# A transformer block on eight cores: the 1 KB transfers of the negated row maxima are issued from ScalarE's queue instead of SyncE's

## The chip, the cores and the metric

The kernel runs on all 8 cores of one Trainium2 chip (cores 0 to 3 on one die, 4 to 7 on the other). Every core runs the same program on its own data, with no exchange between cores. The metric is the device time of one execution in microseconds, which is that of the slowest core.

A core has five engines with an instruction stream each: TensorE (matrix products; its weight loads are shown apart from its products, and overlap them), VectorE, ScalarE, GpSimd and SyncE. In the rows they are PE and PEld, DVE, ACT, POOL and SP. Each takes its instructions in order. SyncE computes nothing: it waits on semaphores and issues transfers. Transfers from any issuing engine are carried out by the core's 16 DMA engines.

## What is computed

A pre-normalised block: causal attention with 32 heads of 16 dimensions and rotary positions, and then a linear layer with routed low-rank experts.

```python
def _L0_attn_ref(x, wq, wk, wv, wo):
    q = (x @ wq).reshape(b, s, H, HD)
    k = (x @ wk).reshape(b, s, H, HD)
    v = (x @ wv).reshape(b, s, H, HD)
    ...
    scores = jnp.einsum('bqhd,bkhd->bhqk', q, k) * scale
    scores = jnp.where(causal[None, None], scores, jnp.finfo(scores.dtype).min)
    probs = jax.nn.softmax(scores, axis=-1)
    out = jnp.einsum('bhqk,bkhd->bqhd', probs, v).reshape(b, s, d)
    return out @ wo
...
x = x + _L0_attn_ref(_layernorm(x, axis=-1), L0_attn_wq, L0_attn_wk, L0_attn_wv, L0_attn_wo)
x = x + _L0_ffn_ref(_layernorm(x, axis=-1), ...)
return x
```

The input has 2 sequences of 1024 tokens of width 512. Four cores share a sequence: each computes the keys and values of all 1024 tokens, and the output for its own 256 queries.

## The kernel before, in words

The order of the work is written out by hand. A long string, PLAN, lists some 700 steps, such as `M 3 4 0` or `exp 2 1`. Every engine walks through the whole list and emits the steps that are its own, so the place of a step in the list is its place in its engine's stream. Engines meet through semaphores alone, and an instruction that waits holds back all that stands behind it on its engine.

The heads are worked off in 8 groups of 4 (g = 0 to 7). Each group goes through the same chain:

1. `M g i a` (TensorE, lines 1015 and 1018) makes a coarse product of queries and keys, and `reduce g i a` (VectorE, lines 816 to 821) takes the negated maximum of each row from it, into `neg_max`.
2. `rows g` (TensorE, line 1024) transposes these maxima, and `round g` on VectorE (line 829) copies them, 8 rows of 128, into `max_rows`.
3. `round g` on the issuing engine (`load_rows`, line 508) sends `max_rows` into one row of each half of `query_stack`, with four transfers of 1 KB. It waits first for VectorE's copy (`shared_read`) and, from g = 3 on, for the products of group g - 3, which used the same of the three stacks. The transfers raise `rows_loaded`.
4. `load g` (SyncE, lines 491 and 493) brings the group's keys and queries, split into a high and a low part, from DRAM into `key_stack` and `query_stack`, with eight transfers. It waits for the stores of those parts to land (`low K` and `low Q`, lines 467 and 469, also on SyncE) and for the products of group g - 3.
5. `S g u` (TensorE, lines 1042 and 1050; 11 units u of up to 512 columns) multiplies the stacks. The row of negated maxima makes each score come out with its maximum subtracted. The first unit of a group, `S g 0`, waits for all of `load g` and for all four transfers of `round g`.
6. `exp g u` (ScalarE, line 678) takes the exponential into `probs`, and `PV g b` (TensorE, line 1075) multiplies by the values.

The scores of a unit go into one of three banks in turn, so each `S` waits for the exponential of the unit three before it (line 1037, `exp_done`). ScalarE also reads the projections out of PSUM (`read`, line 646), makes the high parts (`high`, line 659), copies values (`copy V`, line 667) and outputs (`O`, line 687), and rounds the weights of the last stage (`WT`, line 710). GpSimd makes the low parts (line 576).

In SyncE's stream, the steps `round 0` and `round 1` stand directly behind `load 0`, then `low K 1 1`, `load 1`, `low Q 1 0` and `load 2`. `round 5` stands behind the transfers of the last stage's weights and ahead of `low K 3 0` and `low K 3 1`; `round 6` stands behind `load 6` and ahead of `load 7`.

Of the kernel before, what the change touches and what calls it, by code (L numbers as in the profile page):

```python
# [20 lines left out]
F32 = mybir.dt.float32  # L21
# [16 lines left out]
NB = S // P  # L38
OWN = P // PER_BATCH
# [6 lines left out]
SROWS = SLOTS * HD + 1  # L46
HALF = P // 2
STACKS = 3
# [146 lines left out]
def preln_block(nc, x, wq, wk, wv, wo, w_base_t, b_base, a_t, router_t, b_stack, cos_t, sin_t, consts, out):  # L195
# [18 lines left out]
    read_by_dve = [s for s in shared if s[0] in ("rows", "SEL")]  # L214

    batch_columns = [sum(unit_columns(u) for u in range(len(UNITS)) if UNITS[u][0] == b) for b in range(len(BATCHES))]
    NU = len(UNITS)

    with ExitStack() as ctx:
        def sb(name, shape, dt=F32):  # L220
            return ctx.enter_context(nc.sbuf_tensor(name, shape, dt))

        def sem(name):
            return ctx.enter_context(nc.semaphore(name))
# [8 lines left out]
        query_stack = sb("query_stack", [P, STACKS, 2, 2, NQ], F32R)  # L233
# [11 lines left out]
        max_rows = sb("max_rows", [NB, 2, P], F32R)  # L245
# [98 lines left out]
        rows_loaded = [sem(f"rows_loaded{s}") for s in range(STACKS)]  # L344
        max_filled, max_read, max_ready = sem("max_filled"), sem("max_read"), sem("max_ready")
        shared_filled, shared_read = sem("shared_filled"), sem("shared_read")
        scores_ready, exp_done, pv_done, out_copied = sem("scores_ready"), sem("exp_done"), sem("pv_done"), sem("out_copied")
# [85 lines left out]
        def _(sp):  # L433
# [26 lines left out]
            def store_parts(kind, d, c):  # L460

                r = turn_of[kind, d, c]
                n = width(kind)
                dst = (k_parts[d, :, :, :, c * CHUNK:(c + 1) * CHUNK] if kind == "K" else q_parts[d])
                sp.wait_ge(high_ready, r + 1)
                done = high_stored[d] if kind == "K" else qhigh_stored[d]
                sp.dma_start(dst[:, 0], high_of(kind, d, c).bitcast(F32)).then_inc(done, 16)
                sp.wait_ge(low_ready, r + 1)
                sp.dma_start(dst[:, 1], low[:, r % 2, 0:n].bitcast(F32)).then_inc(low_stored[r % 2], 16)
# [23 lines left out]
                        sp.dma_start(dst[row:row + HD].bitcast(F32), heads[:, single].rearrange("h d t -> d h t")).then_inc(  # L493
                            stack_loaded[s], 16)

            def load_rows(g):

                s = g % STACKS
                sp.wait_ge(shared_read, read_by_dve.index(("rows", g)) + 1)
                if g >= STACKS:  # L500

                    sp.wait_ge(scores_ready, NU * (g - STACKS + 1))
                for half in range(2):
                    row = HALF * half + SROWS - 1
                    for hh in range(2):
                        src = max_rows[0:NB, g % 2, (2 * half + hh) * OWN:(2 * half + hh + 1) * OWN]
                        dst = query_stack[row:row + 1, s, hh, half].rearrange("p (i q) -> p i q", i=NB)
                        sp.dma_start(dst.bitcast(F32), src.bitcast(F32)).then_inc(rows_loaded[s], 16)  # L508

            for step in plan:  # L510
                if step[0] == "low":
                    store_parts(*step[1:])
                elif step[0] == "load":
                    load_stacks(step[1])
                elif step[0] == "round":
                    load_rows(step[1])
                elif step[0] == "end weights":

                    sp.wait_ge(proj_ready, len(rope_items))
                    sp.wait_ge(v_ready, NB)  # L520
                    sp.dma_start(end_weights[0][1], wo.rearrange("(k p) n -> p k n", p=P)).then_inc(end_loaded[0], 16)
                    sp.dma_start(end_weights[1][1], w_base_t.rearrange("(k p) n -> p k n", p=P)).then_inc(end_loaded[1], 16)
                    sp.dma_start(end_weights[2][1][:, :, 0:ER], a_t.rearrange("(k p) n -> p k n", p=P)).then_inc(end_loaded[2], 16)
                    sp.dma_start(end_weights[2][1][:, :, ER:ER + E], router_t.rearrange("(k p) n -> p k n", p=P)).then_inc(end_loaded[2], 16)
                    sp.dma_start(end_weights[3][1], b_stack).then_inc(end_loaded[3], 16)
                    sp.dma_start(bias[:], b_base.partition_broadcast(P)).then_inc(rest_loaded, 16)
                    for t in range(QT):
                        for j in range(P // OWN):
                            row = (t * (P // OWN) + j) * P
                            sp.dma_start(x_own[j * OWN:(j + 1) * OWN, t], x[row:row + OWN]).then_inc(rest_loaded, 16)  # L530
# [91 lines left out]
        def _(act):  # L622
# [5 lines left out]
            def normalise(k):  # L628


                act.wait_ge(rstd_ready, 2 * (k + 1))
                t = k * SMALL_TILES
                nc.scalar.activation(x_in[:, t], x_in[:, t], ACT.Identity, bias=shift[:, t:t + 1], scale=rstd[:, t:t + 1]).then_inc(xn_ready[0], 1)  # L633
# [47 lines left out]
            def copy_output(step):  # L681
# [4 lines left out]
                    act.wait_ge(shared_filled, filled("SEL", (g - OUTS) // 2, 0, QT))  # L686
                nc.scalar.copy(out_raw[:, g % OUTS, cols], ps[:, O_BANK[g], cols]).then_inc(out_copied, 1)

            for step in plan:
                if step[0] == "norm even":  # L690
                    normalise(step[1])
                elif step[0] == "T high":
                    high_x(step[1])
# [537 lines left out]
```

## Time and profile before

| | |
|---|---|
| median of 3 runs | 201.25 us (199.09 to 202.13) |
| the profiled execution | 202.11 us |
| its span on the slowest core (core 3) | 200.3 us |
| spans of the eight cores | 193.1, 197.5, 192.3, 200.3, 192.3, 197.5, 191.3, 198.1 us |
| ScalarE busy, slowest core | 83.8 us (42%) |
| VectorE busy, slowest core | 127.0 us (63%) |

The span goes from the first to the last instruction of a core; the time of the execution is 1.8 us longer than the longest span. A clock of 1.0 in the rows is TensorE's full level of 2.4 GHz, and 0.5 is 1.2 GHz; a number between is the mean of a stretch with both.

### The profile page before, as it was taken

The numbers are of one execution on the slowest core, as the hardware profiler recorded it, in microseconds if no ns is written. First come the engines' busy times: TensorE is split into PE (matmuls) and PEld (weight loads), VectorE is DVE, ScalarE is ACT, GpSimd is POOL, SyncE is SP. The second block draws the span as 40 slices with busy tenths as digits, with TensorE's granted clock in tenths as the row PEclk, the third lists the DMA queues.
The fourth block names the chain that finished last, engine by engine and source line by source line (L and its number), as shares of the span: only waits on it lengthen the run. The fifth ranks groups of instructions, "written<-read, shape, count | busy, mean of one in ns | idle before, by whom it ended". The sixth has DMA issues, their size and how long they took to land.

```text
span 200.3 us, 3600 instructions; the slowest of 8 cores (191.3 to 200.3 us)
## 1 busy us (share of the span) xinstructions
PE 181.4 (91%) x1311; PEld 130.9 (65%) x1311; DVE 127.0 (63%) x284; ACT 83.8 (42%) x176; POOL 73.1 (37%) x78
## 2 busy tenths in 40 slices
PE   7448999997999999999889999799999999997893
PEld 2136888764776777768667766567676776875671
DVE  7399269898777672479739988545337722047663
ACT  2066653320352521443525645357196565641110
POOL 8475696454465010035033200095062044102240
PEclk9955699997999999999979999955589999998799
DMA  5999923235810087299745769995489900000002
GB/s 127 247 280 340 286 86 90 78 103 110 160 29 0 11 198 108 63 167 154 134 153 130 105 134 116 281 333 136 150 139 144 115 1 3 0 3 2 0 0 105
DMA packets 15265, 24.14 MB, mean 121 GB/s; under 512 B 2704, under 2 KB 7952, under 8 KB 15248
## 3 DMA queue, kind: packets, MB, share of 16 engines
q1 hardware_dynamic: 15248, 23.92, 52.9%
q8 instruction: 10, 0.16, 0.4%
q14 instruction: 7, 0.06, 0.1%
HBM read 18.11 MB, written 5.77 MB: 119 GB/s over the span
## 4 chain that ended last, share of the span: by engine, by line
PE 68%; DVE 14%; DMA 7%; SPq 4%; issue 4%; ACT 1%; DVEq 0%
PE ps L963 19%; PE ps L1042 12%; PE ps L1015 11%; PE ps L1075 9%; DMA v_all<-x 4%; DMA query_stack<-q_parts 3%; PE ps L1102 3%; PE ps L1090 3%; PE ps L1050 3%; PE ps L1018 2%; DVE small L749 2%; PE ps L972 2%; DVE swapped L781 1%; DVE swapped L773 1%; SPq L508 1%
## 5 line engine op out<-in xcount | busy, mean ns | idle before, releaser
L678 ACT ACTIVATE probs<-ps 128x384 f32<-128x384 f32 (+3 forms) x88 | 43.3, 522 | 43.7 <-PE ps L1050 27.1
L818 DVE TENSOR_REDUCE max_parts<-ps 128x1 f32<-128x512 f32 x64 | 36.5, 584 | 22.0 <-PE ps L1018 11.0
L1042 PE MATMUL ps<-query_stack,key_stack 113*128 113x512 f32 (+7 forms) x128 | 38.2, 378 | 3.4 <-issue 3.3
L1015 PE MATMUL ps<-k_high,q_diag 128*128 128x512 f32 (+2 forms) x96 | 38.7, 438 | 1.7 <-DVE max_parts L818 1.4
L963 PE MATMUL ps<-xT,w_hl 128*128 128x512 f32 (+1 forms) x144 | 36.3, 387 | 0.0
L1042 PEld LDWEIGHTS ps<-query_stack,key_stack 113*128 113x128 f32 x128 | 25.0, 215 | 6.1 <-issue 4.4
L963 PE MATMUL ps<-w_hl,xT 128*128 128x512 f32 x96 | 27.3, 414 | 0.0
L963 PEld LDWEIGHTS ps<-xT,w_hl 128*128 128x128 f32 x144 | 25.1, 202 | 3.2
L1015 PEld LDWEIGHTS ps<-k_high,q_diag 128*128 128x128 f32 x96 | 20.6, 216 | 8.4 <-DVE max_parts L818 2.9
L568 POOL TENSOR_TENSOR rot<-rot,tables 128x512 f32<-128x512 f32 (+1 forms) x9 | 10.9, 1207 | 33.1 <-DVE swapped L773 33.1
L1075 PE MATMUL ps<-probs,v_all 128*32 128x96 f32 (+7 forms) x512 | 22.6, 310 | 0.0
L816 DVE TENSOR_REDUCE neg_max<-ps 128x1 f32<-128x128 f32 (+3 forms) x32 | 15.0, 484 | 8.0 <-PE ps L1018 7.6
L1050 PE MATMUL ps<-ident_q,mask_k 128*128 128x64 bf16 (+1 forms) x96 | 20.1, 223 | 0.0
L963 PEld LDWEIGHTS ps<-w_hl,xT 128*128 128x128 f32 x96 | 18.0, 199 | 3.1
L838 DVE RECIPROCAL rec<-ps 128x128 f32<-128x128 f32 x8 | 7.5, 945 | 14.8 <-PE ps L1090 14.8
L1050 PEld LDWEIGHTS ps<-ident_q,mask_k 128*128 128x128 bf16 x96 | 9.3, 104 | 10.9 <-issue 6.7
L1075 PEld LDWEIGHTS ps<-probs,v_all 128*32 128x32 f32 x512 | 13.0, 115 | 5.1 <-issue 1.4
L1018 PE MATMUL ps<-mask_q,ident_b 128*128 128x128 bf16 x64 | 15.8, 247 | 0.0
L576 POOL TENSOR_TENSOR low<-rot,k_high 128x512 fp32r<-128x512 f32 x8 | 10.7, 1338 | 12.1 <-DMA q_parts<-low 6.1
L646 ACT COPY rot<-ps 128x512 f32<-128x512 f32 (+1 forms) x12 | 6.2, 517 | 19.6 <-PE ps L963 19.5
L972 PE MATMUL ps<-cst,v_all 128*128 128x128 f32 x32 | 7.7, 405 | 6.4 <-ACT v_all L633 5.5
L561 POOL TENSOR_TENSOR w_hl<-v_all,w_hl 128x512 fp32r<-128x512 f32 x8 | 10.2, 1288 | 7.2 <-ACT w_hl L626 7.2
(100 smaller groups left out, 235.8 us busy)
## 6 DMA issues: line engine op xcount, KB each, us to landing
key_stack<-k_parts SPq DMA_DIRECT2D x16, 256.0 KB, 5.3
v_all<-x SPq DMA_DIRECT2D x4, 512.0 KB, 8.1
k_parts<-k_high SPq DMA_DIRECT2D x8, 256.0 KB
k_parts<-low SPq DMA_DIRECT2D x8, 256.0 KB
key_stack<-k_parts SPq DMA_DIRECT2D x16, 128.0 KB, 5.6
probs<-wv SPq DMA_DIRECT2D x1, 1024.0 KB, 12.9
query_stack<-q_parts SPq DMA_DIRECT2D x16, 64.0 KB, 5.6
raw_end<-wo SPq DMA_DIRECT2D x1, 1024.0 KB, 7.0
```

Source lines behind the costliest of these rows:

```text
L568: nc.gpsimd.tensor_tensor(blocks(mine, kind), blocks(mine, kind), table(0, kind, c), ALU.mult).then_inc(cos_done, 1)
L576: nc.gpsimd.tensor_tensor(low[:, r % 2, 0:n], rot[:, r % 2, 0:n], high_of(kind, d, c).bitcast(F32), ALU.subtract).then_inc(low_ready, 1)
L678: nc.scalar.activation(probs_of[b % 2][:, probs_at(u):probs_at(u) + cols], score_bank(g, u)[:, 0:cols], ACT.Exp, scale=SCALE).then_inc(exp ...
L816: nc.vector.tensor_reduce(neg_max[:, g, i:i + 1], src, AX.X, ALU.max, negate=True).then_inc(max_read, 1)
L818: nc.vector.tensor_reduce(max_parts[:, i - NB // 2, a:a + 1], src, AX.X, ALU.max).then_inc(max_read, 1)
L963: done = mm(out_ap, stationary(a), moving(b), start=first and p == 0, stop=last_of_group and p == 2)
L972: last = tr(ps[:, T_BANK[t % 2], kt * P:(kt + 1) * P], x_in[:, t, kt * P:(kt + 1) * P], ident)
L1015: last = mm(bank, q_diag[:, g % 2, i].rearrange("p h q -> p (h q)"), k_high[:, g // 2 % 2, a * CHUNK:a * CHUNK + n], start=True, stop=not ...
L1018: last = mm(bank[:, n - P:n], ident_b[:], mask_q[:], start=False, stop=True)
L1042: mm(bank[:, at:at + cols], key_stack[rows, s, pair, j * P:(j + 1) * P], query_stack[rows, s, pair, :, j * OWN:NQ], start=at == 0, stop=Fa ...
L1050: last = mm(bank[:, at:at + cols].rearrange("p (h q) -> p h q", h=heads)[:, :, 0:OWN], mask_k[:], ident_q[:, 0:heads], start=False, stop=j ...
L1075: last = mm(ps[2 * HD * h:2 * HD * (h + 1), O_BANK[g], j * OWN:NQ], v_all[:, j, g * GH + h], probs_of[b % 2][:, at:at + w], start=j == 0, ...
```

## The change

The function `load_rows` leaves SyncE's block and stands, with the same waits and the same four transfers, in ScalarE's block. The list of steps is unchanged, so `round g` now stands in ScalarE's stream at its place in the list.

```diff
@@ SyncE's block
-            def load_rows(g):
-
-                s = g % STACKS
-                sp.wait_ge(shared_read, read_by_dve.index(("rows", g)) + 1)
-                if g >= STACKS:
-
-                    sp.wait_ge(scores_ready, NU * (g - STACKS + 1))
-                for half in range(2):
-                    row = HALF * half + SROWS - 1
-                    for hh in range(2):
-                        src = max_rows[0:NB, g % 2, (2 * half + hh) * OWN:(2 * half + hh + 1) * OWN]
-                        dst = query_stack[row:row + 1, s, hh, half].rearrange("p (i q) -> p i q", i=NB)
-                        sp.dma_start(dst.bitcast(F32), src.bitcast(F32)).then_inc(rows_loaded[s], 16)
...
-                elif step[0] == "round":
-                    load_rows(step[1])
@@ ScalarE's block
+            def load_rows(g):
+
+                s = g % STACKS
+                act.wait_ge(shared_read, read_by_dve.index(("rows", g)) + 1)
+                if g >= STACKS:
+
+                    act.wait_ge(scores_ready, NU * (g - STACKS + 1))
+                for half in range(2):
...
+                        nc.scalar.dma_start(dst.bitcast(F32), src.bitcast(F32)).then_inc(rows_loaded[s], 16)
...
-                if step[0] == "norm even":
+                if step[0] == "round":
+                    load_rows(step[1])
+                elif step[0] == "norm even":
```

The streams of TensorE, VectorE and GpSimd are the same in both kernels. Two engines differ.

SyncE before, from the end of `load 0` to `load 1`. The eight transfers of `max_rows` are `round 0` and `round 1`; the stores into `k_parts` behind them are `low K 1 1`.

```order
L491 DMA query_stack<-q_parts 32x2x256
L493 DMA query_stack<-q_parts 16x2x256
L508 DMA query_stack<-max_rows 1x8x32 x8
L467 DMA k_parts<-k_high 8x16x512
L469 DMA k_parts<-low 8x16x512
L491 DMA key_stack<-k_parts 32x2x1024
```

SyncE now, at the same place:

```order
L491 DMA query_stack<-q_parts 32x2x256
L493 DMA query_stack<-q_parts 16x2x256
L467 DMA k_parts<-k_high 8x16x512
L469 DMA k_parts<-low 8x16x512
L491 DMA key_stack<-k_parts 32x2x1024
```

The eight row transfers are gone from here; the stores and `load 1` stand directly behind `load 0`. The line numbers of this block are the same in both kernels.

ScalarE before, around the start of group 0's exponentials: two weight roundings, the copy of value tile 4, the exponentials of units 0 and 1, and the copy of value tile 5.

```order
L626 CAST w_hl<-v_all 128x4x128 x2
L667 COPY v_all<-ps 128x32x16
L678 ACTIVATE probs<-ps 128x512 x2
L667 COPY v_all<-ps 128x32x16
L678 ACTIVATE probs<-ps 128x448 x2
```

ScalarE now, at the same place (lines from here on are 16 smaller than before: 662 is the exponential, 685 the row transfer):

```order
L610 CAST w_hl<-v_all 128x4x128 x2
L685 DMA query_stack<-max_rows 1x8x32 x4
L651 COPY v_all<-ps 128x32x16
L662 ACTIVATE probs<-ps 128x512
L685 DMA query_stack<-max_rows 1x8x32 x4
L662 ACTIVATE probs<-ps 128x512
L651 COPY v_all<-ps 128x32x16
L662 ACTIVATE probs<-ps 128x448 x2
```

`round 0` now stands ahead of the copy of value tile 4, and `round 1` between the exponentials of units 0 and 1.

ScalarE before, in the last third: the last exponentials of group 5, with the rounding of `ar_hl` among them, and the first four of group 6 (two of 512 columns, two of 448).

```order
L678 ACTIVATE probs<-ps 128x320 x2
L710 CAST ar_hl<-raw_end 128x544
L678 ACTIVATE probs<-ps 128x512
L678 ACTIVATE probs<-ps 128x384 x2
L678 ACTIVATE probs<-ps 128x512 x2
L678 ACTIVATE probs<-ps 128x448 x2
L687 COPY out_raw<-ps 128x256
```

ScalarE now, at the same place:

```order
L662 ACTIVATE probs<-ps 128x320 x2
L710 CAST ar_hl<-raw_end 128x544
L662 ACTIVATE probs<-ps 128x512
L662 ACTIVATE probs<-ps 128x384 x2
L685 DMA query_stack<-max_rows 1x8x32 x4
L662 ACTIVATE probs<-ps 128x512 x2
L662 ACTIVATE probs<-ps 128x448 x2
L671 COPY out_raw<-ps 128x256
```

`round 7` now stands directly ahead of group 6's first exponential. In the same way `round 2` now stands behind `read K 2 0` and ahead of `exp 1 4`, `round 4` ahead of `exp 3 0`, `round 5` ahead of `exp 4 0`, and `round 6` between `WT 4` and `WT 5`, with the casts `WT 5` to `WT 7` and `exp 5 0` behind it.

## Rows read from the trace of the kernel before

**Rows 1.** All cores: span, mean granted TensorE clock.

```profile
core 0: 193.1 us, clock 0.954
...
core 3: 200.3 us, clock 0.898
```

**Rows 2.** Page of core 3: busy TensorE; its granted clock in 40 slices (tenths).

```profile
PE 181.4 (91%) x1311; PEld 130.9 (65%) x1311; DVE 127.0 (63%) x284; ACT 83.8 (42%) x176; POOL 73.1 (37%) x78
...
PEclk9955699997999999999979999955589999998799
```

**Rows 3.** Core 0, whom TensorE waited for: total us, times, longest us.

```profile
PE ps L1042 <- issue: 4.5, 3, 3.5
```

**Rows 4.** Core 0, weight loads in time (start, us): first units of groups 1, 3, 4, 6; in brackets the idle time before.

```profile
79.15 0.19 PEld L1042 LDWEIGHTS ps<-query_stack,key_stack 113*128 113x128 f32 x1 [0.49 <-DMA query_stack<-q_parts]
...
111.45 0.19 PEld L1042 LDWEIGHTS ps<-query_stack,key_stack 113*128 113x128 f32 x1 [0.62 <-issue]
...
122.69 0.19 PEld L1042 LDWEIGHTS ps<-query_stack,key_stack 113*128 113x128 f32 x1 [0.59 <-issue]
...
149.44 0.29 PEld L1042 LDWEIGHTS ps<-query_stack,key_stack 113*128 113x128 f32 x1 [3.60 <-issue]
...
152.00 0.08 PEld L1024 LDWEIGHTS ps<-cst,neg_max 128*8 128x8 f32 x1
```

**Rows 5.** Core 0, a stretch: its length, busy us (x instructions) of engines, clock, DMA share.

```profile
150.00:155.00 5.00, 5.00 (x31) 3.59 (x31) 0.28 (x1) 2.54 (x5) 0.00 (x0) 0.52 0.67 101
```

**Rows 6.** Core 0, SyncE in time: rounds 0 and 1, load 1, round 6.

```profile
53.88 12.42 SPq L508 DMA_DIRECT2D query_stack<-max_rows  x8
...
68.30 1.24 SPq L493 DMA_DIRECT2D key_stack<-k_parts  x1
...
71.92 0.43 SPq L493 DMA_DIRECT2D query_stack<-q_parts  x1
...
143.57 2.71 SPq L508 DMA_DIRECT2D query_stack<-max_rows  x4
```

**Rows 7.** Core 0, instructions on max_rows: ns min/median/max, first and last start.

```profile
L508 SPq DMA_DIRECT2D query_stack<-max_rows x32: 625/629/695, 53.9 to 154.8; - x32
```

**Rows 8.** Core 0, VectorE in time: copies of rounds 1, 2, 6 and 7.

```profile
63.35 0.28 DVE L829 CAST max_rows<-ps 8x128 fp32r<-8x128 f32 x1
...
88.76 0.27 DVE L829 CAST max_rows<-ps 8x128 fp32r<-8x128 f32 x1
...
135.44 0.28 DVE L829 CAST max_rows<-ps 8x128 fp32r<-8x128 f32 x1
...
152.47 0.28 DVE L829 CAST max_rows<-ps 8x128 fp32r<-8x128 f32 x1 [5.57 <-PE ps L1024]
```

**Rows 9.** Core 0, ScalarE in time: around rounds 1, 2 and 6.

```profile
61.51 0.60 ACT L678 ACTIVATE probs<-ps 128x512 f32<-128x512 f32 x1 [3.13 <-PE ps L1050]
62.58 0.60 ACT L678 ACTIVATE probs<-ps 128x512 f32<-128x512 f32 x1 [0.47 <-PE ps L1050]
...
84.94 0.49 ACT L678 ACTIVATE probs<-ps 128x384 f32<-128x384 f32 x1
89.29 0.59 ACT L646 COPY rot<-ps 128x512 f32<-128x512 f32 x1 [3.85 <-PE ps L963]
...
134.37 2.19 ACT L710 CAST wb_hl<-raw_end 128x512 fp32r<-128x512 f32 x4
136.44 0.62 ACT L678 ACTIVATE probs<-ps 128x512 f32<-128x512 f32 x1
```

**Rows 10.** Core 0, weight loads in time: units held by ScalarE's place in rounds 1, 2, 6.

```profile
65.13 0.20 PEld L1042 LDWEIGHTS ps<-query_stack,key_stack 113*128 113x128 f32 x1
...
90.52 0.19 PEld L1042 LDWEIGHTS ps<-query_stack,key_stack 113*128 113x128 f32 x1
...
90.79 0.54 PEld L963 LDWEIGHTS ps<-xT,w_hl 128*128 128x128 f32 x3
...
137.89 0.19 PEld L1042 LDWEIGHTS ps<-query_stack,key_stack 113*128 113x128 f32 x1
```

**Rows 11.** Core 3, ScalarE in time: group 0's first exponential.

```profile
63.46 0.60 ACT L678 ACTIVATE probs<-ps 128x512 f32<-128x512 f32 x1 [3.12 <-PE ps L1050]
```

More of the change, by code:

```diff
@@ L687, in copy_output @@
                 nc.scalar.copy(out_raw[:, g % OUTS, cols], ps[:, O_BANK[g], cols]).then_inc(out_copied, 1)
+            def load_rows(g):
[4 more added lines that the diff above has]
+                for half in range(2):
+                    row = HALF * half + SROWS - 1
+                    for hh in range(2):
+                        src = max_rows[0:NB, g % 2, (2 * half + hh) * OWN:(2 * half + hh + 1) * OWN]
+                        dst = query_stack[row:row + 1, s, hh, half].rearrange("p (i q) -> p i q", i=NB)
+                        nc.scalar.dma_start(dst.bitcast(F32), src.bitcast(F32)).then_inc(rows_loaded[s], 16)
             for step in plan:
-                if step[0] == "norm even":
+                if step[0] == "round":
+                    load_rows(step[1])
+                elif step[0] == "norm even":
                     normalise(step[1])
```

## The prediction

> **What bounds the kernel now.** I read the spans and clocks of all cores first [rows 1], then the page of the slowest core [rows 2], then whom TensorE waited for, and where in time, on core 0 [rows 3, 4], and last SyncE and ScalarE at those places [rows 6, 9]. The reader is to see that TensorE sets the pace: it is busy for 181.4 of 200.3 us on core 3, and ScalarE for 42% [rows 2]. A microsecond in which TensorE waits is therefore about a microsecond of the span.
>
> I work on core 0 because its clock is near full level for most of the span: 0.954 against 0.898 on core 3, which has a long stretch of fives [rows 1, 2]. Core 0 loses time at the first units of its groups: 0.49 us for group 1 (until a stack transfer landed), 0.62 for group 3, 0.59 for group 4 and 3.60 for group 6 [rows 4]. The last three are called "issue", as in the sum by releaser [rows 3]: the trace has no landing for the row transfers, and these units wait for them too. After the longest of them the clock is 0.52 over the next 5 us [rows 5], so TensorE works at its lower level of 1.2 GHz for nearly all of that stretch.
>
> SyncE stands behind these waits. It holds rounds 0 and 1 as one block from 53.88 to 66.30, 12.42 us, most of it waiting for round 1's maxima, with load 1 behind it, whose last transfer is issued at 71.92 [rows 6]. Round 6 is issued only from 143.57 to 146.28 [rows 6], though its maxima had been copied by 135.72 [rows 8].
>
> **The change, part by part: what goes.** The 32 row transfers leave SyncE, with their waits. Load 1 no longer stands behind round 1, so it can be issued some 7 us earlier, and group 1's wait of 0.49 goes: 0.5 us. The waits of groups 3 and 4 go with rows that are issued as soon as they are copied: 1.2 us. Group 6's 3.6 us goes too: round 6 can leave 7 us earlier, and load 6 only has to be in time for a TensorE that arrives later by the costs below. Together 5.3 us on core 0. From the other side it may be less, down to nothing if the rows land no earlier; the largest term rests on both transfers.
>
> **What is added.** ScalarE issues 32 transfers. The trace has none on ScalarE, so I bound the price by rows of SyncE. From below it is zero, if the issue costs ScalarE's later work nothing. From above, a transfer took 1.24 us to issue where the queue was full [rows 6], or 5 us a round. The nearest row is the same transfer on SyncE: 629 ns in the median, 625 to 695 on core 0 [rows 7], and a round of four took 2.71 us from the first start to the last end [rows 6]. I take 2.7 us a round. It is no busy time of the engine, but what stands behind it in ScalarE's stream can't start, and the exponential there is what the unit of scores three places later waits for.
>
> Round 1: the copy ends at 63.63 [rows 8], after group 0's first exponential (61.51 plus 0.60) [rows 9]. The transfers take until 66.35, and the second exponential, 0.60 long and now done at 63.18, ends at 66.95. The unit that needs its bank is at 65.13 [rows 10]: 1.8 us lost.
>
> Round 2: the copy ends at 89.03 [rows 8], the transfers at 91.75. Behind them stand an exponential of 0.49 (before at 84.94) and a read of a projection of 0.59 (before at 89.29) [rows 9], done at about 92.2 and 92.8. The unit at 90.52 needs the first, the projection at 90.79 needs the bank that the second frees [rows 10]: 2.0 us.
>
> Round 6: the copy ends at 135.72 [rows 8], when the first of the four weight roundings, which start at 134.37, is done. The transfers end at 138.4, the three other roundings (2.19 us for four, so some 0.52 each) at 140.0, and group 5's first exponential (0.62) at 140.6. The unit that needs it is at 137.89 [rows 9, 10]: 2.7 us, and some 0.4 more, since the exponentials behind it queue up. I take 3.1.
>
> Round 7: with no wait at the start of group 6, TensorE does that group's first three units, a product with the values and the transposition of the maxima, and comes at once to the fourth unit, which needs group 6's first exponential. The transfers now stand ahead of this exponential. Before, the copy ended 0.75 us after the transposition began (152.00 to 152.75) [rows 4, 8]. With 2.7 for the transfers and 0.60 for the exponential the fourth unit waits 4.0 us.
>
> Round 0 has ScalarE idle behind it and costs nothing. Rounds 3, 4 and 5 lie between nothing and 2.7 us each; the work behind them has between a half and all of that as slack against the unit that needs it, and I take 1.3 each, 3.9 together. The sum of what is added is 1.8 + 2.0 + 3.9 + 3.1 + 4.0 = 14.8 us.
>
> A rule of the Trainium skill speaks about this price. The row says 629 ns for each transfer, which makes 20.1 us of issuing for 32 [rows 7], a quarter of ScalarE's 83.8 busy microseconds [rows 2]. The page "DMA: Bandwidth & Descriptors", section "Issuing engines are not separate DMA queues", says that transfers from several engines run on the same 16 engines and that issuing from a second one only saves the sequencer's issue time, "which is usually small relative to the DMA itself". By that rule the added sum would be near nothing and the first rival below would hold; by the row the time moves from a queue that had slack to one that TensorE waits for. I go by the row.
>
> **The sum.** Core 0: 193.1 - 5.3 + 14.8 = 202.6 us. Its loss to the clock after group 6's wait stays, since a wait of 4.0 us takes the place of one of 3.6. The slowest core is core 3, which starts group 0's exponentials 1.95 us later (63.46 against 61.51) [rows 9, 11] from its slower start; its long stretch at the lower level began at a wait for a round, and I let it go with that wait. That gives 204.6 for the longest span. The execution takes 1.8 us more than its span, so 206.4, against 202.11 for the profiled execution: 4.3 us or 2% slower. The profiled execution stands 0.9 us above the median of 201.25. Taken from the median the sum is 205.5; I forecast 206.0.
>
> **The rivals.**
>
> First, the freed SyncE decides: faster. The mechanism is that ScalarE issues almost for free, so the row transfers leave as soon as they are copied and group 6 starts without its 3.6 us. What stays is the wait for the copies, about 1.1 us in round 7 and 0.3 elsewhere. Core 0 would come to 193.1 - 5.3 + 1.4 = 189.2, less 2.4 for the 5 us at a clock of 0.52, so 186.8; with core 3's 1.95 and the 1.8 around the span 190.6 us. For it: SyncE's block of 12.42 us and the rows' late issue [rows 6]. Against it: 629 ns a transfer [rows 7]. It decides from a price of about 0.2 us a transfer downwards.
>
> Second, ScalarE's issue takes about half of SyncE's, 0.33 us. Then a round holds ScalarE for 1.3 us; rounds 1 and 2 cost some 0.6 each, the three middle ones 1.5 together, round 6 1.9 and round 7 2.7, in all 7.3, against 5.3 saved: 193.1 + 2.0 + 1.95 + 1.8 = 198.9, no change that can be measured. For it: nothing in this trace but the range of issue times; against it the same row.
>
> Third, the clock. The new waits of 1.8 to 3.1 us are of the size after which cores of this trace lost clock [rows 2, 5]. If the slowest core falls to the lower level in two more stretches as on core 0, 2.4 us each, the time is 206 + 4.8 = 211. For it: core 3's fives. Against it: the waits of groups 1, 3 and 4 on core 0 were followed by none, and a slow TensorE hides some of what ScalarE adds.
>
> Fourth, the change doesn't do what it says: the rows leave from their own queue but land only behind the loads that are on the same 16 engines. Then the waits of groups 3 and 4 stay, and part of group 6's. That adds 1 to 3 us: 208.
>
> **How the numbers follow.** The forecast holds 0.45, the first rival 0.12, the second 0.22, the third 0.14 and the fourth 0.07. The predicted time is the forecast's, 206.0. The forecast's own range is 201 to 210: 201 if the middle rounds cost nothing and rounds 1 and 2 half of what I sum, 210 if the middle rounds cost their 2.7 us each. The range of 198 to 212.5 leaves out the first rival and little else. A measurement of this kernel tells about 2% from no change, 4.0 us, so slower begins at 205.3. The forecast's case lies above that with 0.34 and below with 0.11; the third rival and most of the fourth are above. Slower is 0.54, the same 0.34, faster 0.12.
>
> **What would show it.** In the profile after, the row transfers on ScalarE should have a median of 600 to 700 ns. ScalarE's waits for VectorE's copies should be new in the list of waits. TensorE's wait at the first unit of group 6 should be gone or below 1 us, and there should be one of about 4 us at the fourth unit of that group, right after the transposition. The waits at group 0's fifth unit and at group 1's eighth should be near 2 us, both for an exponential or a read. SyncE should issue load 1 before 65 us. I would be wrong if ScalarE's issue is far shorter than SyncE's, if the exponentials start while the transfers are issued, or if group 6 still waits for its stack.

## The result: 10% slower, where 2% was forecast

The changed kernel takes 220.47 us in the median of 10 runs (217.66 to 221.57), against 201.39 us (199.09 to 204.35) for the kernel before: a ratio of 1.099, 95% interval 1.093 to 1.106. The direction was the one forecast. The size was not: 206.0 us was given, in a range of 198 to 212.5. Medians and ranges here are of all executions of a kernel, while ratios and intervals leave out those in which cores of a die ran at a lower granted clock and took longer. The profiled execution took 220.09 us, its longest span 218.3 us.

Core 0, on which the prediction was worked out, and the slowest core after (span, mean granted clock):

```profile
core 0: 212.6 us, clock 0.912
...
core 7: 218.3 us, clock 0.891
```

Core 0's clock was 0.954 before [rows 1]. From the page of core 7: TensorE's busy time, its granted clock in 40 slices, and the chain that ended last by engine.

```profile
PE 185.1 (85%) x1311; PEld 132.6 (61%) x1311; DVE 130.0 (60%) x284; ACT 83.2 (38%) x176; POOL 73.1 (33%) x78
...
PEclk9955999999995899996999999956955958999999
...
PE 53%; DVE 12%; issue 12%; ACTq 9%; ACT 6%; DMA 4%; SPq 1%; POOL 1%; DVEq 0%; POOLq 0%
```

A new term stands in the chain: ACTq, 9%, ScalarE's issuing of transfers. TensorE is busy for a smaller share (85%; 91% on the slowest core before [rows 2]), and there are more slices at five and six.

Core 0, all instructions on the row transfers (ns min/median/max, first and last start), to be held against [rows 7]:

```profile
L685 ACTq DMA_DIRECT2D query_stack<-max_rows x32: 627/627/1767, 54.0 to 168.7; - x32
```

The transfer costs ScalarE what it had cost SyncE: 627 ns against 629. Core 0, ScalarE in time around round 1 and round 7 (in brackets the idle time before and what ended it):

```profile
61.67 0.60 ACT L662 ACTIVATE probs<-ps 128x512 f32<-128x512 f32 x1 [3.13 <-PE ps L1050]
63.82 2.62 ACTq L685 DMA_DIRECT2D query_stack<-max_rows  x4
66.49 0.60 ACT L662 ACTIVATE probs<-ps 128x512 f32<-128x512 f32 x1 [4.22 <-issue]
66.98 0.58 ACT L651 COPY v_all<-ps 128x512 f32<-128x512 f32 x1
...
166.71 2.60 ACTq L685 DMA_DIRECT2D query_stack<-max_rows  x4
169.41 2.05 ACT L662 ACTIVATE probs<-ps 128x512 f32<-128x512 f32 x4 [4.48 <-issue]
```

The four transfers take 2.62 us, and the exponential behind them starts 0.05 us after the last one; before it started at 62.58, 1.07 us behind the one ahead of it [rows 9]. What TensorE does meanwhile, core 0, weight loads in time: first the wait in round 1, then those of rounds 2 to 7, with the first units of groups 1, 3, 4 and 6 (85.23, 119.44, 134.57, 164.53) between them.

```profile
67.68 1.99 PEld L963 LDWEIGHTS ps<-xT,w_hl 128*128 128x128 f32 x9 [3.67 <-issue]
...
85.23 0.19 PEld L1042 LDWEIGHTS ps<-query_stack,key_stack 113*128 113x128 f32 x1
...
98.40 0.19 PEld L1042 LDWEIGHTS ps<-query_stack,key_stack 113*128 113x128 f32 x1 [1.73 <-ACT probs L662]
...
112.42 0.19 PEld L1042 LDWEIGHTS ps<-query_stack,key_stack 113*128 113x128 f32 x1 [0.66 <-ACT probs L662]
...
119.44 0.20 PEld L1042 LDWEIGHTS ps<-query_stack,key_stack 113*128 113x128 f32 x1
...
126.25 0.19 PEld L1042 LDWEIGHTS ps<-query_stack,key_stack 113*128 113x128 f32 x1 [1.40 <-ACT probs L662]
...
134.57 0.34 PEld L1042 LDWEIGHTS ps<-query_stack,key_stack 113*128 113x128 f32 x1
...
142.34 0.19 PEld L1042 LDWEIGHTS ps<-query_stack,key_stack 113*128 113x128 f32 x1 [1.61 <-ACT probs L662]
143.34 0.19 PEld L1042 LDWEIGHTS ps<-query_stack,key_stack 113*128 113x128 f32 x1 [0.60 <-ACT probs L662]
...
156.43 0.19 PEld L1042 LDWEIGHTS ps<-query_stack,key_stack 113*128 113x128 f32 x1 [2.77 <-ACT probs L662]
...
164.53 0.20 PEld L1042 LDWEIGHTS ps<-query_stack,key_stack 113*128 113x128 f32 x1
...
170.06 0.29 PEld L1042 LDWEIGHTS ps<-query_stack,key_stack 113*128 113x128 f32 x1 [3.94 <-ACT probs L662]
```

The waits at the first units are gone, all four of [rows 4]: the SyncE side did what was hoped. In their place stand waits for ScalarE in the middle of the groups.

The time is in two places. Core 0's span is 19.5 us longer. Its TensorE was busy for 169.8 of 193.1 us before and is for 180.4 of 212.6 now (a window over the whole span in each trace): it stands still 9.0 us longer, and is busy 10.5 us longer with the same 1311 products. The second part is the clock. Core 0, three stretches behind the waits of rounds 1, 4 and 7: length, busy us (x instructions) of the engines, granted clock, DMA share, GB/s.

```profile
68.00:73.00 5.00, 5.00 (x24) 3.95 (x27) 1.25 (x2) 1.11 (x4) 0.00 (x0) 0.50 0.36 84
127.00:137.00 10.00, 9.89 (x63) 6.13 (x62) 5.16 (x9) 5.03 (x13) 2.55 (x2) 0.57 0.99 290
170.00:175.00 5.00, 4.94 (x15) 3.44 (x15) 0.00 (x0) 2.69 (x8) 0.10 (x1) 0.50 0.00 0
```

A clock of 0.50 is the lower level, 1.2 GHz. From the mean clocks, (1 - 0.912) x 212.6 = 18.7 us of full clock are missing now and (1 - 0.954) x 193.1 = 8.9 before, 9.8 us more: nearly as much as the busy time grew. Not all of it lies behind the new waits. Core 0, the same view of the start of the kernel, before and then after, ahead of the first row transfer (54.0):

```profile
8.00:23.00 15.00, 8.24 (x35) 6.82 (x36) 10.88 (x22) 8.34 (x14) 8.82 (x16) 0.66 0.94 294
```

```profile
8.00:23.00 15.00, 8.69 (x35) 7.05 (x36) 11.19 (x22) 8.34 (x14) 9.26 (x16) 0.54 0.96 308
```

That is 1.8 of the 9.8 us, and yet group 0's first exponential starts only 0.16 us later (61.67 against 61.51). Some 8 us are left for the rest of the kernel.

### The profile page after: what moved, and what is told of

It reads as the page before. It is cut to its first block, busy times and chain, and to the rows that moved or that the text cites. A ratio compares the mean times of both kernels' runs of the same rounds, so it can differ in the third digit from the quotient of the medians.

```text
span 218.3 us, 3600 instructions; the slowest of 8 cores (211.7 to 218.3 us)
## 1 busy us (share of the span) xinstructions
PE 185.1 (85%) x1311; PEld 132.6 (61%) x1311; DVE 130.0 (60%) x284; ACT 83.2 (38%) x176; POOL 73.1 (33%) x78
## 4 chain that ended last, share of the span: by engine, by line
PE 53%; DVE 12%; issue 12%; ACTq 9%; ACT 6%; DMA 4%; SPq 1%; POOL 1%; DVEq 0%; POOLq 0%
PE ps L963 15%; PE ps L1042 10%; ACTq L685 9%; PE ps L1015 8%; PE ps L1075 7%; DMA v_all<-wq 4%; PE ps L1102 4%; ACT probs L662 2%; PE ps L1050 2%; PE ps L972 2%; PE ps L1090 2%; DVE swapped L781 2%; DVE q_diag L808 2%; PE ps L1018 2%; DVE swapped L773 1%
## 5 line engine op out<-in xcount | busy, mean ns | idle before, releaser
L1042 PE MATMUL ps<-query_stack,key_stack 113*128 113x512 f32 (+7 forms) x128 | 40.5, 395 | 12.2 <-ACT probs L662 12.2
L1015 PE MATMUL ps<-k_high,q_diag 128*128 128x512 f32 (+2 forms) x96 | 39.5, 448 | 1.7 <-DVE max_parts L818 1.4
L963 PE MATMUL ps<-xT,w_hl 128*128 128x512 f32 (+1 forms) x144 | 37.0, 395 | 3.7 <-ACT v_all L651 3.6
L1042 PEld LDWEIGHTS ps<-query_stack,key_stack 113*128 113x128 f32 x128 | 26.2, 226 | 16.4 <-ACT probs L662 14.3
L963 PEld LDWEIGHTS ps<-xT,w_hl 128*128 128x128 f32 x144 | 26.2, 214 | 7.0 <-issue 3.9
L963 PE MATMUL ps<-w_hl,xT 128*128 128x512 f32 x96 | 26.2, 402 | 0.0
L552 POOL TENSOR_TENSOR rot<-rot,tables 128x512 f32<-128x512 f32 (+1 forms) x9 | 10.9, 1212 | 39.2 <-DVE swapped L773 39.2
L1075 PE MATMUL ps<-probs,v_all 128*32 128x96 f32 (+7 forms) x512 | 23.7, 318 | 0.1
L1050 PE MATMUL ps<-ident_q,mask_k 128*128 128x64 bf16 (+1 forms) x96 | 20.8, 231 | 0.0
L963 PEld LDWEIGHTS ps<-w_hl,xT 128*128 128x128 f32 x96 | 17.2, 190 | 2.9
L808 DVE TENSOR_SCALAR q_diag<-q_high,cst 128x256 fp32r<-128x256 f32 x32 | 13.3, 439 | 0.5 <-ACT q_high L643 0.3
L630 ACT COPY rot<-ps 128x512 f32<-128x512 f32 (+1 forms) x12 | 6.2, 518 | 14.5 <-PE ps L963 14.5
```

The source lines that it names most:

```text
L808: nc.vector.tensor_scalar(q_diag[:, g % 2, :, h], q_high[:, d % 2].bitcast(F32).rearrange("p (j t) -> p j t", j=NB), head_of[:, a * GH + h ...
L963: done = mm(out_ap, stationary(a), moving(b), start=first and p == 0, stop=last_of_group and p == 2)
L1015: last = mm(bank, q_diag[:, g % 2, i].rearrange("p h q -> p (h q)"), k_high[:, g // 2 % 2, a * CHUNK:a * CHUNK + n], start=True, stop=not ...
L1042: mm(bank[:, at:at + cols], key_stack[rows, s, pair, j * P:(j + 1) * P], query_stack[rows, s, pair, :, j * OWN:NQ], start=at == 0, stop=Fa ...
L1050: last = mm(bank[:, at:at + cols].rearrange("p (h q) -> p h q", h=heads)[:, :, 0:OWN], mask_k[:], ident_q[:, 0:heads], start=False, stop=j ...
L1075: last = mm(ps[2 * HD * h:2 * HD * (h + 1), O_BANK[g], j * OWN:NQ], v_all[:, j, g * GH + h], probs_of[b % 2][:, at:at + w], start=j == 0, ...
```

## The experiments

Three readings of the 19 us were to be told apart: ScalarE is held by issuing; ScalarE is held by its wait for VectorE's copy; or the freed SyncE moves loads to where they collide. A further question was how much of the loss is waiting and how much clock. Step names are those of the list of steps; `send g` is the issuing of round g where it is given a place of its own.

**The wait alone.** ScalarE waits where it does in the changed kernel, and SyncE issues as before.

```diff
-                if step[0] == "norm even":
+                if step[0] == "round":
+                    act.wait_ge(shared_read, read_by_dve.index(("rows", step[1])) + 1)
...
+                elif step[0] == "norm even":
```

> The kernel before, in which ScalarE also waits for VectorE's copy (and for the products of group g - 3) at the place of each round, while SyncE still issues the transfers. My theory: it is the issuing, 2.6 us a round, that holds ScalarE; the wait alone adds some 0.3 us a round and about 1 us in round 7, so 200 to 204 us. Rival, the wait does it (an in-order stream that stops for a copy): most of the 19 us come back, 212 or more. Rival, it is the loads that move once SyncE is free: as before, 200 to 202, and the next kernel slow.

Measured: 201.6 us (199.09 to 202.38, 4 runs) beside 201.5 us for the kernel before. The wait costs nothing that can be measured. The second reading falls.

**The same transfers on ScalarE, later in its stream.**

```diff
-                if step[0] == "round":
+                if step[0] == "send":
...
-    S 0 6; M 2 4 1; V 6 3; exp 0 4; exp 0 5; read Q 2 0; swap Q 2 0; diagonal 3 1; sine Q 2 0; reduce 2 4 0; ones 1; cosine Q 2 0;
+    S 0 6; M 2 4 1; V 6 3; exp 0 4; exp 0 5; read Q 2 0; send 1; swap Q 2 0; diagonal 3 1; sine Q 2 0; reduce 2 4 0; ones 1; cosine Q 2 0;
...
-    exp 6 3; O 5 0 2; exp 6 4; att_high 1 0 2; S 6 5; S 6 6; SEL 2 0 2; invert 2 0; exp 6 5; S 6 7; WT 9; exp 6 6; exp 6 7;
+    exp 6 3; O 5 0 2; send 7; exp 6 4; att_high 1 0 2; S 6 5; S 6 6; SEL 2 0 2; invert 2 0; exp 6 5; S 6 7; WT 9; exp 6 6; exp 6 7;
```

> The changed kernel, with the same transfers on ScalarE, but each round stands later in its stream, where ScalarE was idle before: round 1 behind the read of Q 2 0, round 2 behind exp 1 6, round 4 behind O 2 0, round 5 behind O 3 0, round 6 behind WT 8, round 7 behind O 5 0; rounds 0 and 3 stay. My theory: the issue costs as much, but TensorE waits for nothing behind it, so nearly all of the 19 us go: 196 to 204 us. Rival, the freed SyncE (loads that come earlier and collide) does it: 215 or more, since SyncE's stream is that of the changed kernel.

Measured: 196.28 us (195.59 to 198.21), a ratio to the kernel before of 0.984, interval 0.971 to 0.996. SyncE's stream is that of the changed kernel, so the third reading falls too, and the 32 transfers cost ScalarE as much as ever. Core 0, all of them, and ScalarE in time around round 1:

```profile
L685 ACTq DMA_DIRECT2D query_stack<-max_rows x32: 627/628/1530, 52.9 to 153.1; - x32
```

```profile
65.75 0.49 ACT L662 ACTIVATE probs<-ps 128x384 f32<-128x384 f32 x1 [0.53 <-PE ps L1050]
65.84 0.66 ACTq L685 DMA_DIRECT2D query_stack<-max_rows  x1
66.14 0.37 ACT L630 COPY rot<-ps 128x256 f32<-128x256 f32 x1
66.53 1.94 ACTq L685 DMA_DIRECT2D query_stack<-max_rows  x3
69.41 0.44 ACT L662 ACTIVATE probs<-ps 128x320 f32<-128x320 f32 x1 [2.90 <-PE ps L1050]
```

The issuing ends at 68.47 and the next exponential waits for TensorE until 69.41: the transfers lie in a pause that was there anyway. What decides is the place, not the price.

**Round 5 back on SyncE.** In the kernel with late places group 5's first unit still waited 2.54 us on core 0 (by the weight load at 133.65), since ScalarE found time for round 5 only 4 us after its copy. Rounds 0 to 4, 6 and 7 stay as they were there.

```diff
-    exp 4 7; O 3 0 2; send 5; reduce 6 5 1; reduce 6 6 0; reduce 6 6 1; diagonal 7 1; PV 4 0; PV 4 1; M 6 7 1; exp 4 8; exp 4 9;
+    exp 4 7; O 3 0 2; reduce 6 5 1; reduce 6 6 0; reduce 6 6 1; diagonal 7 1; PV 4 0; PV 4 1; M 6 7 1; exp 4 8; exp 4 9;
@@ SyncE's block
+                elif step == ("round", 5):
+                    load_rows(step[1])
```

> As late_places, with round 5 back on SyncE at the place of the kernel before, since ScalarE has no idle stretch for it in time: in late_places it was issued 4 us after its copy and group 5 waited 2.8 to 4.4 us for it. My theory: these waits fall to those of the kernel before (0.15 to 1.2 us), so 193 to 195.5 us against 196.3 for late_places. Rival, group 6's stack sets the time there anyway and the wait moves on to it: 196 to 197.

Measured: 194.87 us (193.54 to 196.73, 6 runs), ratio 0.976, interval 0.969 to 0.983: the best of the kernels here that have an interval, and faster than the kernel before and the changed one. Group 6 still waits for its stack, on core 0:

```profile
146.59 0.19 PEld L1058 LDWEIGHTS ps<-query_stack,key_stack 113*128 113x128 f32 x1 [3.57 <-DMA query_stack<-q_parts]
```

**The waits filled with work.** TensorE repeats coarse products, whose results nobody reads, in the waits of rounds 1, 4, 5, 6 and 7 of the changed kernel. This adds work and takes no wait away.

```diff
+                for _ in range(n):
+                    mm(ps[:, shared_bank(*step)], q_diag[:, g % 2, 0].rearrange("p h q -> p (h q)"), k_high[:, g // 2 % 2, 0:CHUNK],
+                       start=True, stop=True)
...
-    diagonal 3 0; load 1; low Q 1 0; exp 0 1; copy_V 5; exp 0 2; M 2 1 0; Q 2 0 0; Q 2 0 1; Q 2 0 2; M 2 2 0; S 0 4; M 2 3 0;
+    diagonal 3 0; load 1; low Q 1 0; exp 0 1; copy_V 5; exp 0 2; M 2 1 0; fill 1; Q 2 0 0; Q 2 0 1; Q 2 0 2; M 2 2 0; S 0 4; M 2 3 0;
...
```

> The changed kernel, with repeated coarse products that nobody reads put into TensorE's waits in rounds 1, 4, 5, 6 and 7 (12, 5, 6, 10 and 14 of 512 columns, 0.21 us each, ahead of Q 2 0 0, S 3 3, S 4 3, S 5 3 and S 6 3). The waits stay as long. My theory: the part of the loss that is no waiting (6 us on core 0, 11 on core 7) is TensorE at 1.2 GHz after it stood still, so the mean clock rises from 0.89 to 0.92 on most cores to 0.94 or more, and the time falls to 210 to 215 us. Rival, the clock has another cause, or the extra products only add work: 219 to 224.

Measured: 208.35 us (207.07 to 211.75, 4 runs), 12 us below the changed kernel with more products in it, and below the 210 to 215 expected; the ratio to the kernel before is 1.040, interval 1.028 to 1.051. Core 0, weight loads in time: the twelve repeats in round 1, and the nine loads of the projection behind them.

```profile
63.46 2.60 PEld L1031 LDWEIGHTS ps<-k_high,q_diag 128*128 128x128 f32 x12
67.22 1.13 PEld L963 LDWEIGHTS ps<-xT,w_hl 128*128 128x128 f32 x9 [1.16 <-issue]
```

The same stretch as the first one above, core 0:

```profile
68.00:73.00 5.00, 5.00 (x41) 3.63 (x40) 3.31 (x7) 1.25 (x3) 0.74 (x1) 1.00 0.40 109
```

The projection starts as late as in the changed kernel, once the 0.46 us by which this execution is ahead are taken off. But its nine loads take 1.13 us instead of 1.99, and the clock behind is 1.00 instead of 0.50. The mean clock of core 0 is 0.959. One stretch at 1.2 GHz is left there once the groups have begun, from about 138.5 to 145; it follows round 5's waits of 1.61 and 0.60 us, which the repeats ahead of them did not fill. So the lower clock follows TensorE's standing still, and with the waits left in place it was worth 12 us. Not all of these are the change's: the kernel before lost some to the same cause, after its own waits.

**Round 1 alone, and rounds 4 and 5 alone, on ScalarE**, the others on SyncE as before.

```diff
+                if step[0] == "round" and step[1] in (1,):
+                    load_rows(step[1])
...
```

> The kernel before, with round 1 alone on ScalarE, at the place it has in the changed kernel; the other rounds stay on SyncE. It measures one term of my sum, for which I had 1.8 us less 0.5. By the trace after, TensorE waits 3.8 us at the projection Q 2 0 0, whose bank is freed by the copy of value tile 5, behind the held exponential, and then works at 1.2 GHz: by that the time rises by 4.5 to 6 us, to 205.5 to 208. Rival, my term as it was: 202 to 203.

> The kernel before, with rounds 4 and 5 alone on ScalarE at their places of the changed kernel. I had 1.3 us for each, less 0.6. By the trace after, each costs 3 to 4 us on core 0, waiting and clock together; some of that may be met again by a shorter wait at group 6, which waits for its stack: 204 to 209 us. Rival, my terms: 202 to 203.

Measured: 206.98 us for round 1 (ratio 1.024, 1.013 to 1.035, which is 4.7 us), and 201.65 us for rounds 4 and 5 (1.008, 1.003 to 1.013, 1.6 us). Round 1's term is several times the 1.3 us of my sum. Rounds 4 and 5 cost little by themselves, less than the 204 to 209 us expected and than the rival's 202 to 203. On core 0 of that kernel two new waits of 1.73 and 4.03 us stand in groups 3 and 4, and group 6's wait for its stack is gone: TensorE came later, and load 6 was in time. In the changed kernel group 6 does not wait, so there nothing pays back what they take; that is inferred, not measured.

**Round 7 alone at its early place**, in the kernel with round 5 on SyncE and the others late.

```diff
-    reduce 7 7 1; S 6 0; S 6 1; S 6 2; exp 5 10; PV 5 3; rows 7; round 7; exp 6 0; exp 6 1; exp 6 2; S 6 3; WO 0 0 2; S 6 4;
+    reduce 7 7 1; S 6 0; S 6 1; S 6 2; exp 5 10; PV 5 3; rows 7; round 7; send 7; exp 6 0; exp 6 1; exp 6 2; S 6 3; WO 0 0 2; S 6 4;
```

> As late_mixed, with round 7 alone at the place of the changed kernel, ahead of group 6's first exponential. It measures the term of round 7 for itself, for which I had 4.0 us: by my theory a wait of 3.9 us at the fourth unit of group 6 and 1 to 3 us of clock behind it, so 4 to 7 us more than late_mixed, 199 to 202. Rival, the clock is low there anyway after group 6's wait for its stack, and a part of it hides: 197 to 199.

Measured: 201.46 us (198.91 to 204.77, 10 runs), ratio to the kernel before 0.998 against 0.976 without this edit, so 4.4 us for one round's place. The wait, on core 0, is the 4 us of my sum:

```profile
153.31 0.29 PEld L1058 LDWEIGHTS ps<-query_stack,key_stack 113*128 113x128 f32 x1 [4.04 <-ACT probs L678]
```

**Twice as many transfers of half the size**, all on ScalarE at the places of the changed kernel.

```diff
+                        for i in range(0, NB, NB // 2):
...
+                            dst = query_stack[row:row + 1, s, hh, half, i * OWN:(i + NB // 2) * OWN].rearrange("p (i q) -> p i q", q=OWN)
```

> The changed kernel, with each of the four transfers of a round cut into two of 512 bytes, eight a round, all on ScalarE. My theory, a price by the transfer and not by the byte: a round holds ScalarE for 5.2 instead of 2.6 us, and the waits of rounds 1, 2, 4, 5, 6 and 7 grow by up to 2.6 us each: 12 to 16 us more, 232 to 237 us. Rival, a price by the byte or by the round: 219 to 222.

Measured: 247.6 us (2 runs), ratio 1.235, interval 1.222 to 1.249: 27 us above the changed kernel, more than I had expected. Core 0, all of them:

```profile
L686 ACTq DMA_DIRECT2D query_stack<-max_rows x64: 580/580/1698, 53.7 to 198.2; - x64
```

And ScalarE in time, round 1:

```profile
67.90 4.88 ACTq L686 DMA_DIRECT2D query_stack<-max_rows  x8
```

Half the bytes cost 580 ns instead of 627: the price is one by the transfer. That the excess over 12 to 16 us is clock fits its mean clock of 0.844 on core 0, but was not tested apart.

**GpSimd issues**, at the same places of the list, with ScalarE's stream as before.

```diff
-                        nc.scalar.dma_start(dst.bitcast(F32), src.bitcast(F32)).then_inc(rows_loaded[s], 16)
+                        nc.gpsimd.dma_start(dst.bitcast(F32), src.bitcast(F32)).then_inc(rows_loaded[s], 16)
...
```

> The transfers of the row maxima are issued by GpSimd, at the same places of the list; ScalarE's stream is that of the kernel before, SyncE's that of the changed one. My theory: ScalarE holds nothing, so its waits go; what stands behind a round on GpSimd (the low parts of the keys, which load 1 and load 6 wait for) moves by one issue. If an issue costs GpSimd as much as ScalarE: 195 to 203 us. If it costs several times as much there, the low parts are late and it is 205 to 215. Rival, the freed SyncE: 215 or more.

Measured: 202.88 us (198.74 to 206.86, 4 runs), without an interval; no gain shows. Core 0 in time: GpSimd in round 2, then ScalarE and TensorE behind it.

```profile
88.35 2.10 POOL L583 DMA_DIRECT2D query_stack<-max_rows  x4 [18.69 <-DVE max_rows L829]
...
92.49 0.58 ACT L646 COPY rot<-ps 128x512 f32<-128x512 f32 x1 [7.77 <-POOL low L560]
...
93.19 0.93 PEld L963 LDWEIGHTS ps<-xT,w_hl 128*128 128x128 f32 x3 [3.02 <-issue]
```

A transfer is cheaper there (518 ns in the median, 627 on ScalarE), but GpSimd first waits 18.69 us for the copy, and the low part of the queries behind the round holds the read of the next projection, and that TensorE.

**SyncE in another order**, with all transfers on SyncE.

```diff
...
-    M 4 2 0; K 3 0 3; exp 2 0; read K 3 0; high Q 3 0; S 2 1; load 4; diagonal 5 0; round 3; reduce 4 1 0; low Q 3 0;
-    reduce 4 2 0; load 5; S 2 2; M 4 3 0; M 4 4 0; S 2 3; K 3 1 0; K 3 1 1; M 4 4 1; swap K 3 0; reduce 4 3 0; M 4 5 0; S 2 4;
+    M 4 2 0; K 3 0 3; exp 2 0; read K 3 0; high Q 3 0; S 2 1; send 3; load 4; diagonal 5 0; round 3; reduce 4 1 0; low Q 3 0;
+    reduce 4 2 0; send 4; load 5; S 2 2; M 4 3 0; M 4 4 0; S 2 3; K 3 1 0; K 3 1 1; M 4 4 1; swap K 3 0; reduce 4 3 0; M 4 5 0; S 2 4;
...
```

> ScalarE as in the kernel before; SyncE issues all rounds, but in another order: load 1 ahead of round 1, round 2 and the stores of Q 2 ahead of load 3, round 3 ahead of load 4, round 4 ahead of load 5, round 6 ahead of load 6, and the loads of the bias and of the residual's rows behind round 7. If what was wrong before was only the order in SyncE's stream, this takes the 5.3 us that I had summed for the waits of the kernel before, or most of them, without a transfer on ScalarE: 194 to 198 us. Rival, the rows land no earlier for being issued earlier, behind the stack loads on the same 16 engines: 200 to 203.

Measured: 210.28 us (208.91 to 212.55), ratio 1.054, interval 1.046 to 1.061. A miss: neither I nor the rival had it slower. Core 0 in time: SyncE's issue of the last stage's weights, ScalarE's first rounding of them, which stands ahead of an exponential, and the wait of TensorE behind it.

```profile
125.40 0.40 SPq L521 DMA_DIRECT2D raw_end<-wo  x1
...
132.30 0.62 ACT L711 CAST wo_hl<-raw_end 128x512 fp32r<-128x512 f32 x1 [7.13 <-DMA raw_end<-wo]
...
133.36 0.29 PEld L1043 LDWEIGHTS ps<-query_stack,key_stack 113*128 113x128 f32 x1 [5.66 <-ACT probs L679]
```

By moving round 4 ahead of load 5 I had made load 5, and the weights behind it, late. This is read from the trace, as the moves were not tested one by one: the rounding waits 7.13 us for the weights, the exponential behind it too, and TensorE for that one 5.66 us. GpSimd also waited 8.02 us for a store that now stands later. SyncE's order had less slack than its waits suggest.

**The nine late loads.** The bias and the residual's rows are loaded behind round 7, once in the kernel before and once in the kernel with round 5 on SyncE.

```diff
-                    sp.dma_start(bias[:], b_base.partition_broadcast(P)).then_inc(rest_loaded, 16)
+                elif step[0] == "end rest":
+                    sp.dma_start(bias[:], b_base.partition_broadcast(P)).then_inc(rest_loaded, 16)
...
```

> The kernel before, with the same nine loads behind round 7 and no other edit: does SyncE's order alone give what ScalarE's late places give? Group 6's wait of 3.6 us (core 0) should shrink by what SyncE issues less ahead of it, some 4 us, while the waits of groups 1 to 4 (0.5 to 2 us each) stay: 196 to 199 us. Rival, round 6 and load 6 stay late for another reason: 200 to 202.

> As late_mixed, and the eight loads of the residual's rows and the load of the bias, which nobody reads before the last stage, are issued behind round 7 and load 7 instead of ahead of round 5. In late_mixed group 6 still waits 3.4 to 4.2 us for its stack, whose load stands behind the stores of the low keys, and these behind round 5 and those nine loads (5 us of issuing). My theory: the wait goes or falls below 1 us, and the clock loss behind it too: 189 to 192.5 us. Rival, load 6 is held by GpSimd's low parts or by what is on the 16 engines: 193.5 to 196.

Measured: 196.81 us (193.46 to 200.69, 6 runs, no interval) for the kernel before with this edit, and 197.5 us (195.59 to 199.11), ratio 0.980, 0.971 to 0.989, with the late places. The first looks like a gain of its own, without a transfer on ScalarE: on core 0 group 6 no longer waits, where it had waited 3.60 us. The two do not add; the second misses both the 189 to 192.5 us expected and its rival's 193.5 to 196. On its core 1, SyncE's first transfer of load 6, ScalarE's four of round 6, and TensorE's first unit of group 6:

```profile
135.73 0.34 SPq L491 DMA_DIRECT2D key_stack<-k_parts  x1
...
140.41 0.67 ACTq L702 DMA_DIRECT2D query_stack<-max_rows  x1
...
141.11 1.94 ACTq L702 DMA_DIRECT2D query_stack<-max_rows  x3
...
151.27 0.29 PEld L1059 LDWEIGHTS ps<-query_stack,key_stack 113*128 113x128 f32 x1 [5.35 <-issue]
```

Load 6 leaves only 1.6 us earlier than without the edit (137.37 on the same core), though some 5 us of issuing are gone from ahead of it: SyncE now waits 2.1 us for the copy of round 5, and then, as it did without the edit, some 5 us for the last store of the low keys to land. And group 6 does not wait for load 6, whose last transfers land 6.0 us after their issue, by 145.4. It waits for round 6: ScalarE has issued its four transfers by 143.05, and their 64 packets move only from 146.2 to 149.5, while load 7 and the nine loads fill the 16 engines. That is what the prediction's fourth rival described, here in another kernel; that the loads are what holds them was not tested apart.

## Why the prediction was wrong in size

**What held.** The price was taken from the right row: 627 ns on ScalarE in the median, for 629 on SyncE. The upper bound, 1.24 us, was read as the price at a full queue, which no row shows: the 16 engines were busy for 0.26 of the microsecond before that issue. On ScalarE the longest issue took 1767 ns. The gains came as summed: the first units of groups 1, 3, 4 and 6 wait for nothing, and load 1 is issued from 59.65 on. The net wait was summed to 14.8 - 5.3 = 9.5 us; TensorE on core 0 stands still 9.0 us longer. The wait at the fourth unit of group 6 was to be 4.0 us and is 3.94; round 6 was to cost 3.1 and waits 2.77; round 2 was to cost 2.0 and waits 1.73. The rule of the Trainium skill that an issue is usually small beside its transfer, in the page "DMA: Bandwidth & Descriptors", section "Issuing engines are not separate DMA queues", does not fit these transfers: an issue takes 627 ns, and round 7's packets, with nothing else on the 16 engines, have all moved 0.7 us after the last issue's end. The first and second rivals, which needed a cheaper issue, fall by the 627 ns.

**The step that failed** is the sentence "Its loss to the clock after group 6's wait stays, since a wait of 4.0 us takes the place of one of 3.6." It set the clock's share of the change at zero. What happened instead is that three of the new waits on core 0, not one, were followed by a stretch at 1.2 GHz, one of them ten microseconds long with a mean clock of 0.57. Behind the waits some 8 us of clock more are lost than before, which is most of what the sum on core 0 lacks: 202.6 us were given and 212.6 measured. The kernel with filled waits shows that the clock is the consequence of the waits. It does not follow from each of them, nor from their length alone: none of the stretches came behind the waits of 1.73, 1.61 + 0.60 and 2.77 us, and the longest came behind one of 1.40. What decides between them is open. The third rival named the clock and priced it at two stretches of 2.4 us, with a chance of 0.14; the mechanism was that rival's, at some 8 us instead of 4.8 and in company with the forecast's. Its price was low already in the trace before: [rows 5] cover 5 us, but the stretch at 1.2 GHz lasts there from 148.0 to 154.8, which costs 3.4 us.

**Single terms that were off**, and in part cancelled in the sum of the waits, which was luck. Round 1 was put at 1.8 us, counted at group 0's fifth unit. TensorE stops 3.67 us, earlier in its stream, at a projection: the copy of value tile 5 stands behind the held exponential, and frees that projection's bank. I had followed one instruction behind the transfers, and the one behind that was the one TensorE met first. Rounds 3, 4 and 5, at 1.3 us each, wait 0.66, 1.40 and 1.61 + 0.60 us. All new waits of the weight loads add up to 16.4 us for the 14.8 summed; the products' own waits for ScalarE, which count for the span, to 14.5 (10.9 at the scores, 3.6 at the projection).

**The slowest core.** Core 3's long stretch at the lower level was let go with its wait, and a late start of 1.95 us added. Core 3 did not get its clock back: 0.898 before, 0.890 after. After, another core is slowest, for its clock: core 7 has 0.891 and is 5.7 us behind core 0.

**The fourth rival**, rows that land only behind loads, is refuted for the changed kernel by the first units without a wait. Its rows do land late at times: on core 0 the last packets of round 4 move by 130.2, 4.7 us after the last issue ended, but group 4 starts only at 134.57.

## What to carry to other kernels

An issue occupies its engine's stream even where the engine shows as idle: before moving one, list the two or three instructions that will stand behind it, and find which other engine meets the result of any of them first. The same transfers were worth 19 us of loss or some 3 us of gain by their place in ScalarE's stream alone (some 5 with round 5 back on SyncE). Look at the order in the old engine's stream too: moving nine loads that nobody needs early seems to give as much. And price a wait of TensorE with what it may do to the clock afterwards: here that was nearly as much again as the waits themselves.

## What the runs showed of the hardware

- Transfers of 1 KB took SyncE 629 ns, ScalarE 627 ns and GpSimd 518 ns to issue, and half the size still 580 ns on ScalarE.
- An issue can start before the work ahead of it in the stream has run: with late places the first transfer of round 1 was issued at 65.84, while the exponential that began at 65.75 was running, and before the read that precedes it in the stream began at 66.14. What stands behind it had to wait to its end. The Trainium skill's page "Perfetto Trace Analysis" tells both: in its section on DVE / Act Engine Instructions the sequencer hands an instruction on and then decodes the next, and in the section "DMA Instruction — HWDGE (DVE, Sync)" it is free for the next instruction only at the end of the reported interval. The rows agree: the exponential behind round 1 started 0.05 us after that end.
- TensorE's standing still was followed by the lower level in one kernel and, with the same stop filled by repeated products, by the full level: 0.50 and 1.00 over the same five microseconds. Of the new waits on core 0, those of 3.67, 1.40 and 3.94 us were followed by it, and those of 1.73 and 2.77 us were not.
